# Windowed attention on normalised 224x224 images: parts of x split one half strip further ahead, and the value projection on the two column halves of TensorE

**Profiler page.** One profiled execution on the slowest core, in us unless ns is written; L12 is line 12 of the kernel. 1 busy time (PEld: TensorE's weight loads), 2 busy tenths in 40 slices (PEclk: granted clock), 3 DMA queues, 4 the chain that ended last, 5 costly groups with the idle time before them and its releaser, 6 DMA issues.

```text
span 2494.9 us, 139413 instructions
## 1 busy us (share of the span) xinstructions
PE 2333.3 (94%) x57351; PEld 1763.6 (71%) x57351; DVE 1976.6 (79%) x4342; ACT 1942.9 (78%) x3077; POOL 1662.3 (67%) x1546
## 2 busy tenths in 40 slices
PE   0499999999999999999999999999999999999998
PEld 0377767777677776777767777777767777777776
DVE  8878887888878888788887888878887788766666
ACT  0488877888778887888878887788877888788886
POOL 1367766776666776777766776667766777677775
PEclk9999999999999999999999999999999999999999
DMA  9667767666667776677766676667767677444452
GB/s 341 246 236 266 270 233 270 246 264 262 242 258 265 260 264 242 255 265 270 267 236 260 260 265 258 246 257 270 266 236 266 244 263 270 159 176 180 180 179 104
DMA packets 110780, 611.25 MB, mean 245 GB/s; under 512 B 13089, under 2 KB 13409, under 8 KB 110689
## 3 DMA queue, kind: packets, MB, share of 16 engines
q1 hardware_dynamic: 110688, 610.42, 65.5%
HBM read 404.85 MB, written 205.52 MB: 245 GB/s over the span
## 4 chain that ended last, share of the span: by engine, by line
PE 69%; issue 15%; POOL 10%; DVE 3%; ACT 2%; POOLq 0%; SPq 0%; DVEq 0%; ACTq 0%; DMA 0%
PE qk_ps L670 18%; PE y_ps L750 13%; PE v_ps L670 13%; PE pt_ps L678 9%; PE qk_ps L736 8%; PE sc_ps L718 8%; POOL xl L272 7%; POOL xh L278 3%; DVE moments L369 1%; ACT xn L581 1%; ACT prob L594 1%; DVE stats L467 0%; DVE os L420 0%; POOL pnorm L285 0%; ACT qk L590 0%
## 5 line engine op out<-in xcount | busy, mean ns | idle before, releaser
L285 POOL TENSOR_TENSOR pnorm<-prob,rinv 128x392 f32<-128x392 f32 x512 | 433.4, 846 | 740.2 <-DVE rinv L409 740.2
L272 POOL TENSOR_TENSOR xl<-xn,xh 128x784 f16<-128x784 f32 x512 | 835.5, 1632 | 2.1 <-ACT xn L581 1.9
L420 DVE SCALAR_TENSOR_TENSOR os<-y_ps,bias,xs 128x392 f32<-128x392 f32 x1024 | 628.8, 614 | 23.6 <-PE y_ps L750 23.1
L390 DVE TENSOR_REDUCE smax<-sc_ps 128x8 f32<-128x392 f32 x512 | 289.4, 565 | 386.6 <-PE sc_ps L718 373.0
L358 DVE BATCH_NORM_STATS2 stats<-st 128x392 f32 (+1 forms) x992 | 544.1, 558 | 4.6 <-DMA st<-x_dram 4.4
L590 ACT ACTIVATE qk<-qk_ps 128x784 f32<-128x784 f32 x512 | 422.3, 825 | 150.0 <-PE qk_ps L670 135.2
L581 ACT ACTIVATE xn<-xs,gn 128x784 f32<-128x784 f32 x435 | 477.2, 1097 | 64.0 <-issue 64.0
L750 PE MATMUL y_ps<-ot,woT 64*128 64x224 f32 (+1 forms) x4096 | 509.7, 366 | 0.9 <-DVE os L420 0.9
L278 POOL CAST xh<-xn 128x784 f16<-128x784 f32 x512 | 439.5, 858 | 79.8 <-ACT xn L581 79.8
L670 PEld LDWEIGHTS v_ps<-w_hi,xh 128*128 128x128 f16 x4096 | 357.9, 98 | 165.9 <-issue 165.9
L616 ACT ACTIVATE ot<-qk_ps 128x392 f32<-128x392 f32 x512 | 257.1, 502 | 274.1 <-PE qk_ps L736 274.1
(11 more groups left out here) (78 smaller groups left out, 3180.6 us busy)
## 6 DMA issues: line engine op xcount, KB each, us to landing
xs<-x_dram SPq DMA_DIRECT2D x256, 784.0 KB, 5.4
out_dram<-os SPq DMA_DIRECT2D x256, 784.0 KB, 3.7
st<-x_dram SPq DMA_DIRECT2D x248, 784.0 KB, 6.7
id_sb<-ident_dram SPq DMA_DIRECT2D x1, 64.0 KB, 4.0
wo_sb<-wo_dram SPq DMA_DIRECT2D x2, 32.0 KB, 3.5
wq_sb<-wq_dram SPq DMA_DIRECT2D x1, 32.0 KB, 5.5
wk_sb<-wk_dram SPq DMA_DIRECT2D x1, 32.0 KB, 5.0
wv_sb<-wv_dram SPq DMA_DIRECT2D x1, 32.0 KB, 4.6
```

The source lines that it names most:

```text
L272: nc.gpsimd.tensor_tensor(xl[j][:, w, 0:TOK], xn[j][:, w, :], xh[j][:, w, 0:TOK], ALU.subtract).then_inc(xl_ready, 1)
L285: nc.gpsimd.tensor_tensor(pnorm[n % 2][:, :, 0:TOK], prob[n % 2][:, :, :], rinv[n % 2][:, :].unsqueeze(2).to_broadcast([P, PAIRS, TOK]), A ...
L390: nc.vector.tensor_reduce(smax[:, :], scores(), AX.X, ALU.max).then_inc(mqk_done, 1)
L420: nc.vector.scalar_tensor_tensor(po, y_ps[h][:, 0:QCOL].rearrange("p (i c) -> p i c", i=WIN), bias[:, :], px, ALU.add, ALU.add).then_inc(y ...
```

**Timings so far.**

| what | before |
|---|---|
| median of 3 runs | 2494.2 us (2492.19 to 2497.36) |
| profiled execution, own time | 2496.73 us |
| its span | 2494.9 us |
| busy PE / PEld | 2333.3 us (94%) / 1763.6 us (71%) |
| busy DVE / ACT / POOL | 1976.6 us (79%) / 1942.9 us (78%) / 1662.3 us (67%) |
| matmuls | 57351 |
| granted TensorE clock | 0.992 |

**Computes.**

```python
def conv_ref(x, wq, wk, wv, wo, bn_gamma, bn_beta, bn_mean, bn_var):   # x: normalised input
    Q, K, V = (einsum('bchw,oc->bohw', x, w) for w in (wq, wk, wv))    # 128 -> 64 channels
    Qw, Kw, Vw = to_win(Q), to_win(K), to_win(V)                       # windows of 49 tokens
    attn = softmax(einsum('nqc,nkc->nqk', Qw, Kw) * 64 ** -0.5)
    ow = einsum('nqk,nkc->nqc', attn, Vw)                              # back to the image
    y = einsum('bchw,oc->bohw', ow, wo)                                # 64 -> 128 channels
    inv = bn_gamma / sqrt(bn_var + 1e-5)
    return y * inv + (bn_beta - bn_mean * inv)

out = x + conv_ref(group_norm(x), ...)
```

**Modification.** The leads of the split into xh and xl and of the normalisation grow by one half strip each; the buffers stay as they are. In the values, the pair of windows that was one 128-column stationary operand becomes two of 64 columns, each written to its own half of the PSUM partitions, so that the first goes to one column half of the array and the second to the other. There are twice as many matmuls for the values; the moving operand of each is the same 64 columns.

```diff
-SPLIT_LEAD = 9
-XN_LEAD = 11
+SPLIT_LEAD = 10
+XN_LEAD = 12
...
                 for b in range(PAIRS):
-                    pair = [part[j][:, w + 2 * b:w + 2 * b + 2, :].rearrange("p w t -> p (w t)") for part in (xh, xl)]
-                    last = split_products([v_ps[:, b * MID:(b + 1) * MID]], [pair], [(w_hi[2][:, :], w_lo[2][:, :])])
+
+                    pair = [[part[j][:, w + 2 * b + a, :] for part in (xh, xl)] for a in range(2)]
+                    last = split_products([v_ps[PAD * a:PAD * (a + 1), b * MID:(b + 1) * MID] for a in range(2)],
+                                          pair, [(w_hi[2][:, :], w_lo[2][:, :])] * 2)
                 last.then_inc(v_done, 1)
```

**Predicted.** TensorE was taken to set the pace, its chain of waits almost without a gap; 2494 + 250 (half-width values) - 40 (earlier low half) gave about 2700 us, range 2455 to 2890 us.

**Effect.** New time over old: 0.9832, so faster.

| | before | after |
|---|---|---|
| median | 2493.19 us (2489.41 to 2497.36) | 2451.03 us (2450.06 to 2453.24) |
| ratio | | 0.9832, 95% interval 0.9814 to 0.9849 |
| span of the profiled execution | 2494.9 us | 2449.2 us |
| matmuls | 57351 | 69639 |
| busy PE / PEld | 2333.3 / 1763.6 us | 2312.6 / 1866.2 us |

What follows compares the result with a forecast made beforehand.

Steps and rivals of the forecast that it cites:

- the earlier low half: Projection's wait for xl on TensorE: x's low half ready one half strip earlier saves 0.05 us of 4.49, 40 us in all.
- The price of the half-width values: Values on TensorE: 48 half-width products take 1.3 us, 0.5 us more in each half strip, 250 us in all.
- two readings of the attended product: Cost of the half-width values: 1.77 us at 74 ns per product, or 0.88 us at the 18 ns instruction rate.
- All on the path: Values on TensorE: the extra 0.5 us counts in each of 512 half strips, as scores and attended values follow in order.
- the stalls between images: Stalls between images: the low half being ready earlier saves 15 us there, besides 25 us over 512 half strips.
- The way named for the other side: Values on TensorE: both column halves load and stream at once, 0.8 us or less, about 2460 us; faster had chance 0.26.

**Why the prediction was wrong.**

The prediction was 2700 us (2455 to 2890 us), slower; the kernel takes 2451.03 us, 1.7% faster. The main cause is the earlier low half of x: before, the projection waited for a low half (xl) that GpSimd had ready only just in time or too late, and with the split one half strip further ahead it no longer does. With the two leads alone raised by one half strip, and the values as before, the kernel took 2453.3 us, a ratio of 0.9841 (0.9821 to 0.9861), against 0.9832 (0.9814 to 0.9849) for the whole change. With the new values alone it took 0.9996 (0.9985 to 1.0007) of the time before.

- **The price of the half-width values: wrong, and the step that failed.** The prediction put 48 half-width products at 1.3 us for each half strip, 0.5 us more than before and 250 us in all, halfway between two readings of the attended product. They take 0.76 us, a little less than the 0.81 us of the 24 full-width ones, because 0.10 us of gap in front of them is gone; from start to start the products themselves take 0.05 us more. The attended product, fp32 on four quadrants of the array (74 ns per load and product on each), was the wrong yardstick for fp16 on two halves; whether type or shape of the tile makes the difference, no run here separates. With both blocks of every pair sent to one half, 48 products took 1.51 us, so a load and a product on a half take 31 ns, little more than the 29 ns between the full-width ones, and two halves work side by side. The duration of a half-width load (0.11 us, no less than that of a full-width one) was taken as a sign that it is slow; but loads overlap, and a column half takes the next one after 31 ns.
- **Another estimate of such loads.** The Trainium skill, "TensorE: Matmul & The Clock Gate", section "LDWEIGHTS (loading the stationary operand)", gives a load the time of its columns over 1.2, which makes an estimate of 53 ns for 64 columns, and "TensorEngine Tiling (Array Packing)", section "Restrictions", lists fast weight load among what column tiling disables. By these two, 24 loads on each half would take 1.28 us, about the prediction's size. The traces disagree: 31 ns from one half-width load and product to the next on the same half, 0.76 us for the values. No run here shows which way of loading was used; the measured spacing decides.
- **"All on the path": right for a longer stage, wrong for a shorter one.** Lengthening the values' stretch by 0.76 us lengthened the step by 0.69 us. Shortening it by 0.50 us, by leaving out two of the three products, left the median step at 4.45 us and brought 10 us. The attended product waits for ScalarE's copy of queries and keys, which starts when the projection ends: its first load comes 1.06 us after the copy's start where the values take 0.81 us, and 1.05 us where they take 0.76 us. So all but 0.01 us of the 0.05 us that the half-width values save goes into that wait.
- **The earlier low half: right in size, in part by luck.** The prediction counted 40 us, 25 us in plain half strips and 15 us at the stalls between images. The leads alone gave 40 us (1.59% of 2493.55 us). But the stalls gave next to nothing: the steps that are long because VectorE computes the statistics of the next image exceed 4.5 us by 61.3 us in all before and by 59.7 us after. In them the 10 us of idle time in front of the projection are gone, but TensorE's waits in front of the scores and the attended product grew from 31 to 36 us. Instead, with the whole change, 29 us came from every fourth step, the one that ends behind TensorE's loop branch: its median fell from 4.68 to 4.45 us. Before, the projection's first load there came 0.22 us after xl was ready, and 0.05 us after it at two of the other three positions; with xl ready a half strip earlier the medians of all positions are 4.44 to 4.52 us. The 0.22 us go with the branch: with the loop body twice as long, at the place from which the branch was gone, the load came less than 0.17 us after xl in 55 of 62 passes, and as soon as 0.05 us. Why a wait behind the branch ends so late stays open.
- **The way named for the other side** was the right one: both halves at once at the old spacing, the values at 0.8 us or a little less, and the removed wait alone left, for about 2460 us. It came out at 2451 us, below the range's lower end.

**What to carry to other kernels.**

What a small tile of the array costs is read from the distance between two starts on one tile of that type and width, not from how long a load lasts, and not from a tile of another type and shape. A stage on the busiest engine is only on the path if nothing beside it takes as long: here a copy on ScalarE runs beside values and scores, ends as late as they do, and makes a faster stage worthless while a slower one costs nearly in full. A producer that ends just in time (0.05 us before its consumer) is worth a step of lead where the buffers allow it, even though its waits look small.

**What the runs showed of the hardware.**

With TensorE's loop body unrolled from 4 to 8 half strips, with the same instructions for each half strip, the kernel went from 2494.04 to 2930.36 us, and an instruction queue moved 9.37 MB instead of 0.16 MB: over 63 passes of the loop 146 KB each, in packets of about 16 KB. So a body of 4 half strips stays in place between passes, and one of 8 is fetched anew in every pass. The kernel lost some 7 us in each (436 us over 63 passes). Behind the branch TensorE stood idle for 3.66 us (median of the passes, 297 us in all); the rest is not all fetching. After one such stall, of 3.53 us, the granted clock was 0.59 on average from 749.2 to 756.0 us, part of that at the lower level of 1.2 GHz, and the projection took 2.17 us where it takes 1.14 us elsewhere; over the whole run the clock was 0.935 against 0.992. The Trainium skill, "Runtime: NRT & Kernel Launch", section "Instruction fetch mechanics", tells of refills in blocks of 16 KiB, and of a stall where the target of a taken branch has to be fetched first; the packets and the idle time behind the branch agree with it.

A full-width product right after half-width ones starts 0.10 us late (0.264 us against 0.166 us behind the projection; 0.13 us against 0.03 us between the first pair and the second when only the first was on the halves). A half-width product behind half-width ones shows no such gap.

A wait of TensorE behind its loop branch ends later than elsewhere: 0.22 us after the end of the work waited for, against 0.05 us. With that work ready a half strip earlier, the branch costs nothing that the step shows (median 4.45 us, as at the other positions).
